# Attention output projection as three f16 products, divided and projected at earlier steps, with the loads of x held back

**Profiler page.** One profiled execution on the slowest core, in us unless ns is written; L12 is line 12 of the kernel. 1 busy time (PEld: TensorE's weight loads), 2 busy tenths in 40 slices (PEclk: granted clock), 3 DMA queues, 4 the chain that ended last, 5 costly groups with the idle time before them and its releaser, 6 DMA issues. The chain is left out here.

```text
span 1381.6 us, 27386 instructions
## 1 busy us (share of the span) xinstructions
PE 1301.5 (94%) x9946; PEld 644.7 (47%) x9946; DVE 937.4 (68%) x1813; ACT 736.8 (53%) x956; POOL 419.5 (30%) x688
## 2 busy tenths in 40 slices
PE   4897789999999999999999999999999999999998
PEld 2333344544545454454545445454544545444554
DVE  6975767767775876767677676768677685844362
ACT  2165355656566565646556564655656565554321
POOL 1322324233232423323242332423243232423110
PEclk9999899999999999999999999999999999999999
DMA  6213031220404022040312204040221203020200
GB/s 181 92 34 124 19 103 33 79 80 17 135 17 125 28 79 80 25 129 17 120 32 79 80 24 128 17 142 15 84 69 39 97 17 127 17 80 16 78 16 16
DMA packets 70358, 92.89 MB, mean 67 GB/s; under 512 B 11244, under 2 KB 41548, under 8 KB 70220
## 3 DMA queue, kind: packets, MB, share of 16 engines
q1 hardware_dynamic: 70220, 91.09, 20.6%
HBM read 36.97 MB, written 25.69 MB: 45 GB/s over the span
## 5 line engine op out<-in xcount | busy, mean ns | idle before, releaser
L588 ACT ACTIVATE probs<-psB,exp_scale 128x1024 f32<-128x1024 f32 x320 | 356.5, 1114 | 254.6 <-PE psB L1152 253.4
L1245 PE MATMUL psC<-h1h,w 128*128 128x512 f16 x992 | 378.8, 382 | 2.1 <-issue 2.1
L1245 PE MATMUL psC<-h1l,w 128*128 128x512 f16 x992 | 376.7, 380 | 0.0
L512 POOL TENSOR_SCALAR_AFFINE_SELECT probs<-probs 128x256 f32<-128x256 f32 (+1 forms) x448 | 200.4, 461 | 417.0 <-ACT probs L588 416.9
L520 POOL TENSOR_SCALAR_AFFINE_SELECT diag<-diag 128x1024 f32<-128x1024 f32 x104 | 113.9, 1095 | 326.9 <-ACT diag L596 326.9
L596 ACT ACTIVATE diag<-psA 128x1024 f32<-128x1024 f32 x104 | 106.6, 1025 | 98.9 <-PE psA L1075 98.3
L1174 PE MATMUL psV<-probs,vv 128*32 128x512 f32 (+3 forms) x2048 | 152.8, 439 | 6.8 <-POOL probs L512 5.6
L1245 PEld LDWEIGHTS psC<-h1h,w 128*128 128x128 f16 x992 | 96.8, 98 | 132.9 <-issue 48.5
L906 DVE SCALAR_TENSOR_TENSOR h1l<-psC,h1h 128x512 f16<-128x512 f32 x124 | 84.0, 687 | 88.0 <-ACT h1h L621 87.2
L1245 PEld LDWEIGHTS psC<-h1l,w 128*128 128x128 f16 x992 | 97.4, 98 | 87.0 <-issue 0.6
L906 DVE SCALAR_TENSOR_TENSOR h2l<-psC,h2h 128x512 f16<-128x512 f32 x124 | 84.9, 685 | 75.7 <-ACT h2h L621 75.7
(11 more groups left out here) (211 smaller groups left out, 1882.4 us busy)
## 6 DMA issues: line engine op xcount, KB each, us to landing
outs<-osum SPq DMA_DIRECT2D x64, 256.0 KB, 2.1
x_in<-in_L_attn_x SPq DMA_DIRECT2D x16, 512.0 KB, 9.7
qS<-qkh SPq DMA_DIRECT2D x32, 256.0 KB
kS<-qkh SPq DMA_DIRECT2D x32, 256.0 KB, 2.8
att<-outs SPq DMA_DIRECT2D x32, 256.0 KB
rsum<-recips SPq DMA_DIRECT2D x32, 256.0 KB
x<-in_L_attn_x SPq DMA_DIRECT2D x16, 512.0 KB, 9.1
out<-x SPq DMA_DIRECT2D x32, 256.0 KB, 2.2
```

Source lines behind the costliest of these rows:

```text
L512: last = pool.affine_select(out=d, in_=d, compare_op=ALU.is_ge, fill=0.0, base=0, pattern=[[0, d.shape[1]], [1, P]], channel_multiplier=-1)
L588: act.activation(probs[:, slot(par, u), :, :], psB[:, :, :], ACT.Exp, scale=exp_scale[:, 0:1]).then_inc(s_exp, 1)
L1245: done = pe.matmul(c_bank(c, m), w1[:, k, m * P:(m + 1) * P], h1[part][:, k, :], start=(k == 0 and part == 0), stop=(k == KF - 1 and part ...
```

**Starting point.**

| | before |
|---|---|
| time, median of 3 (lowest, highest) | 1381.28 us (1378.96, 1383.31) |
| the profiled execution: its own time, its span | 1383.29 us, 1381.6 us |
| granted PE clock, mean | 0.992 |
| PE busy | 1301.5 us, 94% |
| DVE busy | 937.4 us, 68% |
| ACT busy | 736.8 us, 53% |
| POOL busy | 419.5 us, 30% |
| chain that ended last | PE 10%, DVE 1%, ACT 1%, DMA 1%, issue 1% |

**Task.**

```python
def attn(x, Wq, bq, Wk, bk, Wv, bv, Wo, bo, gamma, beta):   # 16 heads of 16
    q, k, v = (split_heads(x @ W + b) for W, b in ((Wq, bq), (Wk, bk), (Wv, bv)))
    att = einsum('bhtd,bhsd->bhts', q, k) * (1.0 / sqrt(16))
    att = softmax(where(causal, att, -inf), axis=-1)
    o = einsum('bhts,bhsd->bhtd', att, v)                   # merged to 256 channels
    y = o @ Wo + bo
    return layernorm(y) * gamma + beta

def ffn(x, k0, k1, k2, s0, s1, s2):       # _conn_dense: x @ where(k, 1, -1)
    h = relu(s0 * conn_dense(k0, concatenate([x, -x], -1))) * 2    # 512 -> 1024
    h = relu(s1 * conn_dense(k1, h)) * 2                           # 1024 -> 1024
    return s2 * conn_dense(k2, h)                                  # 1024 -> 256

x = x + attn(layernorm(x), ...)
x = x + ffn(layernorm(x), ...)
```

**Patch.**

- The projection takes both operands split into f16 parts: high x high, high x low, low x high, three matmuls in the place of one f32 matmul. ACT rounds each half of the divided `att` to f16 (`attention_high`), DVE subtracts to get the low part (`attention_low`).
- `wo` is scaled by a power of two from its largest entry and split at the start (`wo_row_max`, `wo_spread`, `wo_max`, `wo_high`, `wo_parts`). The reciprocal of that scale is applied where the bias is added. A bound for V that contains the bias (`bvk`, one more small load) sets the scale of `wv`.
- The division moves from steps 14 and 15 to 10 and 11, the projection from 19 and 24 to 17 and 21, and the steps of the norms behind it by some steps.
- On SP the load of `x1` (and, as SP issues in order, the load of `x_in` behind it) waits until `rsum` has landed.
- In the iterations at the start the difference for `w0` moves from step 20 to step 90 of iteration 1, and PE gets 8 more filler matmuls at step 17 and 8 at step 53 of iteration 2.

```diff
-        DIVIDE_AT, PROJECT_AT = (14, 15), (19, 24)
-        Y_STATS_AT, Y_CENTER_AT = (23, 24, 27, 28), (30, 31, 32, 33)
-        X1_AT, X1_STATS_AT = (34, 40, 43, 44), (35, 41, 44, 45)
+        DIVIDE_AT, PROJECT_AT = (10, 11), (17, 21)
+        Y_STATS_AT, Y_CENTER_AT = (21, 22, 24, 25), (28, 29, 30, 31)
+        X1_AT, X1_STATS_AT = (32, 36, 40, 44), (33, 37, 41, 45)
...
                     if c is not None and step == 17:
+                        sp.wait_ge(s_rb, 32 * (c + 1))
+                        sp.sem_inc(s_seen, 1)
                         if past(c, 1):
                             sp.wait_ge(s_out, 32 * (c - 1))
                         sp.dma_start(x1[par][:, :, :], xv[c]).then_inc(s_res, 16)
...
+            def attention_high(c, n):
+                act.wait_ge(s_att, 2 * c + n + 1)
+                cols = slice(n * (T // 2), (n + 1) * (T // 2))
+                act.activation(att_[0][:, :, cols], att[:, :, cols], ACT.Copy).then_inc(s_ath, 1)
...
+            def wo_high():
+                act.wait_ge(s_wos, 4)
+                act.activation(wo_[0][:, :, :], wo[:, :, :], ACT.Copy, scale=ws[:, 4:5]).then_inc(s_woh, 1)
...
+                    if not looped and i == 1 and step == 92:
+                        wo_high()
+                    for n in range(2):
+                        if c is not None and own_step(i, step) == DIVIDE_AT[n] + 1:
+                            attention_high(c, n)
...
-                dve.wait_ge(s_bias, 16 * 8)
+                dve.wait_ge(s_bias, 16 * 9)
+                dve.scalar_tensor_tensor(out=su[:, 32:34], in0=bvk[:, :], scalar=-1.0, in1=bvk[:, :], op0=ALU.mult, op1=ALU.max)
...
+            def wo_row_max():
+                dve.tensor_reduce(ws[:, 0:1], wo[:, :, :].rearrange("p k c -> p (k c)"), AX.X, ALU.max,
+                                  apply_absolute_value=True).then_inc(s_wom, 1)
+                dve.wait_ge(s_wom, 1)
+                dve.tensor_scalar(diag_t, ident[:, :], ws[:, 0:1], None, ALU.mult).then_inc(s_wod, 1)
...
+            def wo_parts():
...
+                dve.wait_ge(s_woh, 1)
+                dve.scalar_tensor_tensor(out=wo_[1][:, :, :], in0=wo[:, :, :], scalar=ws[:, 4:5], in1=wo_[0][:, :, :],
+                                         op0=ALU.mult, op1=ALU.subtract).then_inc(s_wol, 1)
...
+            def attention_low(c, n):
+                dve.wait_ge(s_ath, 2 * c + n + 1)
+                cols = slice(n * (T // 2), (n + 1) * (T // 2))
+                dve.tensor_tensor(att_[1][:, :, cols], att[:, :, cols], att_[0][:, :, cols], ALU.subtract).then_inc(s_atl, 1)
...
-                dve.tensor_tensor(y[:, 2 * n:2 * n + 2, :], psV[:, :].rearrange("p (n c) -> p n c", n=2),
-                                  bo_r[:, None, :].to_broadcast([P, 2, C]), ALU.add).then_inc(s_y, 1)
+                dve.scalar_tensor_tensor(out=y[:, 2 * n:2 * n + 2, :], in0=psV[:, :].rearrange("p (n c) -> p n c", n=2),
+                                         scalar=ws[:, 5:6], in1=bo_r[:, None, :].to_broadcast([P, 2, C]),
+                                         op0=ALU.mult, op1=ALU.add).then_inc(s_y, 1)
...
+                            if own_step(i, step) == DIVIDE_AT[n] + 2:
+                                attention_low(c, n)
...
-                    if not looped and i == 1 and step == 20:
+                    if not looped and i == 1 and step == 90:
                         w0_difference()
+                    if not looped and i == -1 and step == 64:
+                        wo_row_max()
+                    if not looped and i == -1 and step == 95:
+                        wo_max()
+                    if not looped and i == 1 and step == 91:
+                        wo_parts()
...
                 if half == 0:
-                    pe.wait_ge(s_att, 2 * c + 1)
+                    pe.wait_ge(s_atl, 2 * c + 1)
+                    if not past(c):
+                        pe.wait_ge(s_wol, 1)
...
                     for k in range(KC):
-                        last = pe.matmul(psV[:, n * C:(n + 1) * C], att[:, k, t * P:(t + 1) * P], wo[:, k, :],
-                                         start=(k == 0), stop=(k == KC - 1))
+                        for m in range(3):
+                            last = pe.matmul(psV[:, n * C:(n + 1) * C], att_[PARTS[m][1]][:, k, t * P:(t + 1) * P],
+                                             wo_[PARTS[m][0]][:, k, :], start=(k == 0 and m == 0),
+                                             stop=(k == KC - 1 and m == 2))
...
+                if i == 0 and step == UNIT_AT[0]:
+                    pe.wait_ge(s_wom, 2)
...
+                    if not looped and i == 2 and step in (PROJECT_AT[0], Z_AT[0]):
+                        for n in range(4):
+                            idle_work(i, step)
```

More of the change, by code:

```diff
@@ L35, in layer_kernel @@
     TOP = 2.0 ** 11
+    WO_TOP = 2.0 ** 14
     MASK = 2.0 ** 15
@@ L64, in layer_kernel @@
         wo = sb("wo", [P, KC, C], f32)
+        wo_ = [sb(f"wo{n}", [P, KC, C], f16) for n in "hl"]
+        ws = sb("ws", [P, 8], f32)
         bqk = sb("bqk", [P, 4], f32)
+        bvk = sb("bvk", [P, KC], f32)
         rows = sb("rows", [P, 4, C], f32)
@@ L99, in layer_kernel @@
         att = sb("att", [P, KC, T], f32)
+        att_ = [sb(f"att{n}", [P, KC, T], f16) for n in "hl"]
         rsum = sb("rsum", [P, KC, T], f32)
@@ L182, in layer_kernel @@
         s_att = sem("attention_divided")
+        s_ath = sem("attention_high_ready")
+        s_atl = sem("attention_low_ready")
+        s_wos = sem("wo_steps")
+        s_wom = sem("wo_maxima_taken")
+        s_wod = sem("wo_maxima_on_diagonal")
+        s_wob = sem("wo_maxima_spread")
+        s_woh = sem("wo_high_ready")
+        s_wol = sem("wo_low_ready")
         s_res = sem("residual_loaded")
@@ L365, in _ @@
                         sp.dma_start(bqk[e * ROWS:(e + 1) * ROWS, j:j + 1], src).then_inc(s_bias, 16)
+                sp.dma_start(bvk[:, :], bv.rearrange("(k p o) -> p k o", p=P, o=1)).then_inc(s_bias, 16)
             sp.dma_start(rows[:, 0, :], bv.partition_broadcast(P)).then_inc(s_wts, 16)
@@ L740, in setup @@
                                        apply_absolute_value=True))
+                dve.scalar_tensor_tensor(out=su[:, 4:6], in0=su[:, 4:6], scalar=float(C), in1=su[:, 32:34],
+                                         op0=ALU.mult, op1=ALU.add)
                 step(dve.scalar_tensor_tensor(out=su[:, 0:4], in0=su[:, 22:26], scalar=float(C), in1=su[:, 18:22],
@@ L755, in setup @@
                 dve.tensor_scalar(scale_w[:, 2:4], f[:, 0:2], su[:, 30:31], TOP / XN_SCALE, ALU.mult, ALU.mult)
-                dve.tensor_scalar(scale_w[:, 4:6], rf[:, 4:6], 1.0, None, ALU.mult)
-                step(dve.tensor_scalar(scale_w[:, 6:8], rf[:, 4:6], XN_SCALE, None, ALU.mult))
+                dve.tensor_scalar(scale_w[:, 4:6], rf[:, 4:6], TOP, None, ALU.mult)
+                step(dve.tensor_scalar(scale_w[:, 6:8], rf[:, 4:6], XN_SCALE * TOP, None, ALU.mult))
                 dve.tensor_tensor(diags, ident[:, None, :].to_broadcast([P, 8, P]),
@@ L780, in setup, with wo_max, step @@
                 dve.tensor_tensor(wv[1][:, :, :], wv_raw, wv[0][:, :, :], ALU.subtract).then_inc(s_wrdy, 1)
+            def wo_row_max():
[3 more added lines that the diff above has]
+                dve.tensor_scalar(diag_t, ident[:, :], ws[:, 0:1], None, ALU.mult).then_inc(s_wod, 1)
+            def wo_max():
+                dve.wait_ge(s_wob, 1)
+                dve.tensor_reduce(ws[:, 1:2], psV[:, 0:P], AX.X, ALU.max).then_inc(s_wom, 1)
+            def wo_parts():
+                steps = [0]
+                def step(ins):
+                    steps[0] += 1
+                    ins.then_inc(s_wos, 1)
+                    dve.wait_ge(s_wos, steps[0])
+                dve.wait_ge(s_wom, 2)
+                step(dve.tensor_scalar(ws[:, 2:3], ws[:, 1:2], 1.0e-15, None, ALU.max))
+                bits = ws[:, 2:3].bitcast(i32)
+                step(dve.tensor_scalar(bits, bits, 0x7F800000, None, ALU.bitwise_and))
+                step(dve.reciprocal(ws[:, 3:4], ws[:, 2:3]))
+                dve.tensor_scalar(ws[:, 5:6], ws[:, 2:3], 1.0 / (TOP * WO_TOP), None, ALU.mult)
+                step(dve.tensor_scalar(ws[:, 4:5], ws[:, 3:4], WO_TOP, None, ALU.mult))
+                dve.wait_ge(s_woh, 1)
+                dve.scalar_tensor_tensor(out=wo_[1][:, :, :], in0=wo[:, :, :], scalar=ws[:, 4:5], in1=wo_[0][:, :, :],
+                                         op0=ALU.mult, op1=ALU.subtract).then_inc(s_wol, 1)
             def signs():
@@ L1184, in project @@
                 else:
-                    pe.wait_ge(s_att, 2 * c + 2)
+                    pe.wait_ge(s_atl, 2 * c + 2)
                     pe.wait_ge(s_y, 2 * c + 1)
@@ L1272, in ffn_third, with wo_spread @@
                     done.then_inc(s_c3, 1)
+            def wo_spread():
+                pe.wait_ge(s_wod, 1)
+                pe.matmul(psV[:, 0:P], ones, diag_t, start=True, stop=True).then_inc(s_wob, 1)
```

(4 more changed lines are left out.)

**Outcome.** The kernel now needs 2.8% more time.

The changed kernel took 1418.17 us (median, 1417.49 to 1423.27) beside 1381.64 us for the kernel before: 1.028 of its time, 95% interval 1.0263 to 1.0297. That is 36.5 us slower, far outside the range.

A forecast was written before the change was run, and what follows sets the result against it. The prediction took PE, busy 94% of the span, to bound the kernel in the middle of the program. Its sum was 1381.3 - 13.4 (projection) - 4 (waits) + 3 (start, rounding and subtraction) = 1367 us, range 1357 to 1379 us.

The forecast's parts named there:

- a half of the projection falls from 1.73 to 1.31 us: Projection on PE: twelve f16 matmuls replace four f32 ones, saving 0.42 us per half, 32 times, 13.4 us.
- Held back, the loads of x should leave the load of the reciprocals faster by 3 to 5 us: Loads on SP: holding x back speeds the reciprocals' load by 3 to 5 us, about what the earlier division needs.
- 4 us of waits come back: PE's waits for the divided attention, 5.3 us in four places: 4 us of them credited as saved.
- The rounding and subtraction have slack on ScalarE and VectorE: Added work per row on ACT and DVE: about 2.6 us, both engines said to have slack.
- the charge with the start is 3 us: Scale and split of wo, small load, 16 filler matmuls at the start, plus rounding and subtraction: 3 us charged.
- The way to a slower kernel: Reciprocals land near 693, ACT and DVE stand at the early division: 2 us per row, 1400 us; slower given 0.10.

**Why the prediction was wrong.**

The main cause of the measured 36.5 us: the f16 split put a copy into ScalarE's in-order stream at step 11, right behind a division that was moved up to step 10, and the reciprocals that the division needs land later than ScalarE gets there (in the iteration that was read, ScalarE stands at the copy from 534.2, and the reciprocals are in at 538.5). Two instructions of step 12 that were ready to run stand behind that copy, ScalarE's copy of diagonal score blocks out of PSUM and an exponential, and TensorE stands for them: 50.3 us for such copies and exponentials in all, 3.5 us before. Shown from three sides: with the spread values loaded early, from x in place of the reciprocals, and every engine's work at its place the kernel took 1371.90 us; with the early steps and the held loads but the f32 projection, so without the copy and the subtraction, 1376.83 us; with the f16 products and the held loads but the late steps, 1376.74 us. So with the loads of x held, each half of the change is about 0.2% faster than the kernel before; together they cost 1418.17 us. (The f16 products without the held loads and the early steps took 1385.09 us, 0.4% more than the kernel before.) No run separates the copy from the subtraction on VectorE that belongs to it; that it is the copy is read from the chain of waits in the trace, which runs from the reciprocals over the division, the copy, ScalarE's score copy and exponential to TensorE.

- *TensorE bounds the kernel, and a half of the projection falls from 1.73 to 1.31 us, 13.4 us in all.* Right in mechanism and in the size per half: 1.31 us was measured where the granted clock was 1.00. What it brought was less even without the early steps, 3.3 us with the loads of x held (interval of the ratio 0.9958 to 0.9992). Two things read from the trace go the other way: the 16 filler matmuls that the change adds at the start take about 3.4 us at 0.215 us each, the pace of such matmuls there, some of it in time in which TensorE was idle, and TensorE waits 9.8 us for the low part where it waited 5.3 us for the division. The rest of the difference stays open.
- *Held back, the loads of x should leave the load of the reciprocals faster by 3 to 5 us, about what the earlier division needs, and 4 us of waits come back.* This is the step that failed first. The time from the issue of that load to the division that waits for it was 7.6 us in the mean of the rows with the loads of x held, and 9.0 us with the same steps and the loads not held: 1.4 us, not 3 to 5. The forecast put 3 to 5 of the 9.5 us between issue and division in the kernel before down to the loads of x, a share that none of its rows shows; the loads of the attention and of the reciprocals need most of that time, those 7.6 us, by themselves. The division moved up by four steps, about 3.4 us at 0.86 us a step, for that gain of 1.4 us: its wait for the reciprocals rose from 14.7 to 42.8 us. While the division stood at the late steps, holding the loads back was worth more than the 4 us credited: 1376.74 us with them held, 1385.09 us without.

  The Trainium skill, "DMA: Bandwidth & Descriptors", section "Measured (HBM→SBUF, 128 partitions, SWDGE, issued from GpSimd)", has 6.15 us for a load of 1 MB. By that, as an estimate, the four loads of 256 KB issued from 529.27 would be in at 535.4. The trace does not agree: the division that waits for them starts at 538.56. The figure of the Trainium skill is for a load issued from GpSimd, and these are issued from SP; the measurement decides.
- *The rounding and subtraction have slack on ScalarE and VectorE, and the charge with the start is 3 us.* This failed with it, for ScalarE. It is busy 53% of the span and has the time for the work, but such a share does not show what stands behind the copy in that engine's order while it waits, and the forecast put nothing for that in its sum. With the division alone at step 10 and the copy at step 15 the kernel took 1383.70 us, though VectorE stood 39.4 us for the reciprocals. What the start costs by itself was not measured.
- *The way to a slower kernel: the reciprocals land late, ScalarE and VectorE stand, 2 us a row, 1400 us.* This is what happened, and it was given a chance of 0.10. It was under-priced as well: in the iteration that was read TensorE stood 2.9 us. Beside the kernel with the late steps and all else of the change, the profiled span is 41.7 us longer, 33.5 us of it idle time of TensorE and 8.2 us more busy time (1300.8 after 1292.6) at a granted clock of 0.984 after 0.995. That busy time is why TensorE's total did not fall with the shorter projection.

**What to carry to other kernels.**

Before a step is moved up, find out when its last input lands, and how much of the time from issue to landing is that transfer's own; only the rest can be won by moving other transfers away. Here a copy of 0.63 us on an in-order engine cost TensorE 2.9 us in the iteration that was read, because it waited with ready work queued behind it. So charge such an instruction with what stands behind it, not with its own duration, and put it behind the work that another engine is about to need. Two edits that each pay a little can lose together when one lengthens a wait and the other puts urgent work behind it, so time them apart.

**What the runs showed of the hardware.**

The clock after a gap. Stretches of the changed kernel (sum of the stretch, busy us of PE, PEld, DVE, ACT, POOL, then granted clock, DMA share, GB/s):

```profile
868.00:870.00 2.00, 0.81 (x4) 0.20 (x2) 0.82 (x2) 0.09 (x1) 0.00 (x0) 1.00 0.02 8
870.00:872.00 2.00, 0.49 (x4) 0.13 (x4) 1.17 (x2) 2.00 (x3) 0.33 (x1) 0.77 0.50 163
872.00:874.00 2.00, 1.60 (x11) 0.53 (x8) 0.99 (x2) 2.00 (x5) 1.96 (x3) 0.50 1.02 349
874.00:876.00 2.00, 2.00 (x11) 1.40 (x10) 2.00 (x4) 1.05 (x2) 0.79 (x3) 0.50 0.07 21
```

After PE stood for 3.1 us between 868.8 and 872.5, the granted clock fell to 0.50, the 1.2 GHz level, and came back only in 876 to 878. The twelve matmuls of a half of the projection took 2.56 us there (873.88 to 876.44), in place of 1.31 us. The gap at 538.6 to 541.9, in which PE stood for 2.9 us, was followed by no such fall (1.00 in the stretches up to 547). Two other stretches show that the length of the gap does not decide it:

```profile
461.00:463.00 2.00, 2.00 (x17) 1.51 (x16) 2.00 (x4) 1.71 (x3) 0.76 (x2) 1.00 0.34 117
...
1121.00:1123.00 2.00, 2.00 (x8) 1.11 (x9) 2.00 (x4) 1.91 (x3) 0.82 (x1) 0.50 0.00 0
```

The first follows 3.6 us of standing (2.96 and 0.61 us), the second 2.5 us (1.88 and 0.61 us). So a gap is charged a second time in some rows and not in others; what decides it stays open.

The loads of the attention and of the reciprocals do not fill the DMA engines even when nothing runs beside them. Stretches of the changed kernel before and after the held loads of x start:

```profile
533.00:535.00 2.00, 2.00 (x12) 0.93 (x11) 2.00 (x4) 1.24 (x2) 0.41 (x1) 1.00 0.48 172
...
541.00:543.00 2.00, 1.39 (x14) 0.64 (x11) 0.62 (x2) 2.00 (x4) 1.95 (x3) 1.00 1.08 376
```

172 GB/s at a DMA share of 0.48 for these loads, 376 GB/s at 1.08 for the loads of x. Why the former keep only half of the engines busy was not tried.
